# Local attention with the key corners of two heads in one block, and VectorE's order of outputs and sine products

**Profiler page.** The page is one execution under the profiler, slowest core; times in us unless marked ns, Lnnn a source line. Parts: engine busy times, 40 slices in busy tenths (PEclk is TensorE's granted clock), DMA queues, the critical chain, the costliest instruction groups (busy, mean ns, idle before and its releaser), DMA issues.

```text
span 3681.3 us, 93609 instructions
## 1 busy us (share of the span) xinstructions
PE 3410.3 (93%) x23496; PEld 2893.4 (79%) x23496; DVE 2503.1 (68%) x9367; ACT 2714.9 (74%) x6677; POOL 1763.3 (48%) x2082
## 2 busy tenths in 40 slices
PE   7999999999998799998999999999999999999996
PEld 5888888888887588877778877787787777877885
DVE  4666666666665677776777777776777767777775
ACT  5666666666676587777787777887777877778874
POOL 1000000000000676666766767666667667677662
PEclk9999999999999799999999999999999999999998
DMA  3010010000001000000000000000000000000000
GB/s 105 36 41 37 38 38 37 36 38 37 36 38 55 19 4 4 8 10 23 4 4 8 28 8 4 8 28 8 4 1 11 25 8 4 8 28 7 5 4 15
DMA packets 62376, 78.96 MB, mean 21 GB/s; under 512 B 30070, under 2 KB 41972, under 8 KB 60916
## 3 DMA queue, kind: packets, MB, share of 16 engines
q1 hardware_dynamic: 61940, 74.13, 5.9%
HBM read 24.85 MB, written 1.05 MB: 7 GB/s over the span
## 4 chain that ended last, share of the span: by engine, by line
PE 64%; DVE 12%; issue 11%; ACT 10%; ACTq 1%; POOL 1%; DMA 1%; DVEq 0%; SPq 0%; POOLq 0%
PE bank L1429 9%; PE bank L1402 9%; PE bank L1503 8%; PE bank L447 6%; PE bank L1486 6%; PE bank L1409 5%; PE bank L1313 4%; PE bank L1315 4%; PE bank L1314 4%; DVE turns L1172 3%; PE bank L1494 3%; PE bank L439 3%; ACT qk_raw L935 3%; DVE ssum L1177 2%; PE bank L1478 2%
## 5 line engine op out<-in xcount | busy, mean ns | idle before, releaser
L505 ACT ACTIVATE p_e<-s_m,row_min 128x128 f32<-128x128 f32 (+2 forms) x2560 | 953.8, 425 | 7.4 <-DVE row_min L463 2.9
L463 DVE CUSTOM_DVE_ANT_0 s_m<-bank,mask_l,q_neg 128x128 f32<-128x128 f32 (+1 forms) x1536 | 500.0, 362 | 390.2 <-PE bank L1486 359.6
L1503 PEld LDWEIGHTS bank<-v_both,p_t 128*128 128x128 f32 x4608 | 598.2, 192 | 211.4 <-issue 122.9
L521 ACT ACTIVATE p_t<-bank 128x256 f32<-128x256 f32 (+2 forms) x1024 | 463.5, 453 | 376.8 <-PE bank L1409 244.1
L1503 PE MATMUL bank<-v_both,p_t 128*128 128x65 f32 x4608 | 625.9, 272 | 119.1 <-DVE o_n L495 85.7
L771 POOL TENSOR_TENSOR rinv<-sfl,neg_half 128x8 f32<-128x8 f32 x384 | 676.0, 1760 | 0.0
L463 DVE CUSTOM_DVE_ANT_0 s_m<-bank,mask_w,sink_g 128x128 f32<-128x128 f32 (+1 forms) x1024 | 387.6, 415 | 398.4 <-PE bank L1402 397.2
L544 POOL TENSOR_TENSOR row_sink<-row_min,rows_b 128x4 f32<-128x4 f32 x256 | 51.3, 200 | 1075.4 <-DVE row_min L463 1075.4
L1486 PE MATMUL bank<-f_arena 128*128 128x256 f32 (+1 forms) x1536 | 512.6, 416 | 13.9 <-issue 13.4
L769 POOL TENSOR_TENSOR r_s<-turns 128x512 f32<-128x512 f32 x384 | 493.0, 1284 | 30.7
L1402 PE MATMUL bank<-turns 128*128 128x256 f32 (+1 forms) x1024 | 414.1, 486 | 0.2 <-issue 0.2
(11 more groups left out here) (153 smaller groups left out, 6948.1 us busy)
## 6 DMA issues: line engine op xcount, KB each, us to landing
w_stage<-wr_arena SPq DMA_DIRECT2D x40, 384.0 KB, 2.6
raw<-in_wqkv SPq DMA_DIRECT2D x7, 1536.0 KB, 6.1
w_stage<-wr_arena SPq DMA_DIRECT2D x40, 256.0 KB, 2.3
w_stage<-wg_arena SPq DMA_DIRECT2D x24, 384.0 KB, 2.6
w_stage<-wg_arena SPq DMA_DIRECT2D x24, 256.0 KB, 2.3
wo_l<-in_wo_l SPq DMA_DIRECT2D x12, 256.0 KB, 2.8
f_in<-x_cur SPq DMA_DIRECT2D x24, 128.0 KB
f_in<-x_cur SPq DMA_DIRECT2D x24, 127.0 KB
```

Source lines behind the costliest of these rows:

```text
L463: nc.vector.tensor_tensor_reduce(out=s_m[:, h % a.ring, e * w:(e + 1) * w], in0=bank[B_S[t]][:, e * w:(e + 1) * w], in1=mask, scale=scale( ...
L505: last = nc.scalar.activation(p_e[:, h % a.ring, o:o + w], s_m[:, h % a.ring, e * w:(e + 1) * w], ACT.Exp, bias=row_min[:, c:c + 1], scale ...
L521: nc.scalar.activation(p_t[:, t, 0:2 * (pad + w)].rearrange("p (e n) -> p e n", e=2)[:, :, 0:w], bank[B_T[t]][:, 0:2 * (pad + w)].rearrang ...
L1503: last = nc.tensor.matmul(o_ps(e, t), p_t[:, t, c:c + P], v_l[:, t - k, 2 * p + e, :], start=(k == 0), stop=(k == t))
```

**Starting point.**

- time, median of 3 (lowest to highest): 3684.87 us (3680.76 to 3685.86)
- the profiled execution, its time and its span: 3683.15 us, 3681.3 us
- mean granted clock of TensorE: 0.983
- busy over the span: TensorE, ScalarE, VectorE, GpSimd: 93%, 74%, 68%, 48%
- busy between 2400 and 2800 us: TensorE, ScalarE, VectorE, GpSimd: 369.59, 316.11, 293.89, 277.66 us
- idle of TensorE before the value products: 119.1 us, of it 85.7 for the normalised outputs
- the chain that ended last: PE 64%, DVE 12%, issue 11%, ACT 10%
- sine products, row sums (VectorE), a chunk of 512 columns: two in 0.75 us, 0.68 us
- key chunk, 64 x 512 (ScalarE), mean of one: 586 ns
- eviction of probabilities (ScalarE), 320 and 256 columns: 433, 375 ns

**Task.**

```python
# HEADS = 16, DIM_HEAD = 64, WINDOW = 32, float32
q, k, v = split((shift_tokens(x) @ Wqkv[i]), 3)          # heads: b h n d
q, k = l2norm(q) * q_scale, l2norm(k) * k_scale
q = q * cos * scale + rotate_half(q) * sin * scale
k = k * cos / scale + rotate_half(k) * sin / scale
# windows of 32 queries see their own window and the one before it,
# masked to keys j with i - 32 <= j <= i
sim = where(mask, -max, (q @ k2.T) * 8.0)
x = softmax(sim) @ v2 @ Wo[i] + x
a, gate = split(layernorm(shift_tokens(x)) @ W1[i] + b1[i], 2)
x = (a * gelu(gate)) @ W2[i] + b2[i] + x
```

**Modification.** Tile 1's masked scores of the two heads are laid out side by side with their corners adjacent: head 1 as [own 128, corner 32], head 0 as [corner 32, own 128]. The key arena holds a second copy of head 1's corner behind its own keys, and the mask a second, swapped form. One 128-column transpose takes both corners, its first 32 columns are evicted, and one product with v_c, a block that holds the corner values of both heads in separate columns with zeros around them, starts the accumulation of both. Two small transfers for each half batch fill v_c, and the order of the weight transfers among them changes. On VectorE the cosine product stays where it was; the sine products and the row sum follow the normalised outputs.

```diff
@@ the arena of keys, ScalarE
                     for e in range(2):
                         r = slice(HD * e, HD * e + HD)
-                        last = nc.scalar.activation(kt_l[r, 4 * z:4 * z + 4, e, ts], turned[r], ACT.Copy)
+                        last = nc.scalar.activation(kt_l[r, 4 * z:4 * z + 4, e * S + c % 2 * P:e * S + c % 2 * P + P], turned[r],
+                                                    ACT.Copy)
+                    if c % 2 == 0:
+                        last = nc.scalar.activation(kt_l[r, 4 * z:4 * z + 4, 2 * S:2 * S + LOCAL], turned[r, :, P - LOCAL:P],
+                                                    ACT.Copy)
@@ spans: width of the exponentials, columns evicted
-        A_SPANS, B_SPANS = ((0, P), (0, S)), ((0, P), (P - LOCAL, P + LOCAL))
+        A_SPANS, B_SPANS = ((P, 2 * P), (S, 2 * S)), ((P, 2 * P), (P + LOCAL, 2 * P + LOCAL))
@@ ScalarE, eviction of the probabilities
-                    nc.scalar.activation(p_t[:, t, 0:2 * (pad + w)].rearrange("p (e n) -> p e n", e=2)[:, :, 0:w],
-                                         bank[B_T[t]][:, 0:2 * (pad + w)].rearrange("p (e n) -> p e n", e=2)[:, :, 0:w],
-                                         ACT.Copy).then_inc(done.sem, 1)
+                    nc.scalar.activation(p_t[:, t, 0:n], bank[B_T[t]][:, 0:n], ACT.Copy).then_inc(done.sem, 1)
@@ SyncE, the corner values
+            def place_corners(z, it):
+
+                sp.wait_ge(lp_act.sem, lp_act.after(it * 2 + z, 5))
+                settle(sp)
+                for e in range(2):
+                    sp.dma_start(v_c[(2 - e) * LOCAL:(3 - e) * LOCAL, 4 * z:4 * z + 4, e * VW:(e + 1) * VW],
+                                 v_l[P - LOCAL:P, 0, HC * z:HC * z + HC, :].rearrange("p (q e) d -> p q e d", e=2)[:, :, e, :],
+                                 ).then_inc(v_moved[z].sem, 16)
@@ TensorE
             def tr(h):
-                t = h % 2
+                t, probs = h % 2, B.p_e[:, h % B.ring, :]
+                w = P + t * LOCAL
                 for e in range(2):
-                    for k in range(t + 1):
-                        o, c = (e * (t + 1) + k) * P, (e * (t + 1) + t - k) * P
-                        last = nc.tensor.transpose(bank[B_T[t]][:, o:o + P], p_e[:, h % B.ring, c:c + P], ident[:, :])
+                    c = 0 if e == 1 else 2 * w - P
+                    last = nc.tensor.transpose(bank[B_T[t]][:, e * P:(e + 1) * P], probs[:, c:c + P], ident[:, :])
+                if t == 1:
+                    last = nc.tensor.transpose(bank[B_T[t]][:, 2 * P:3 * P], probs[:, P - LOCAL:2 * P - LOCAL], ident[:, :])
                 return last
 
-            def pv(h):
+            def pv(h, it):
                 h %= LH
                 p, t = h // 2, h % 2
+                if t == 1:
+                    if p % (LP // 2) == 0:
+                        moved = v_moved[p // (LP // 2)]
+                        pe.wait_ge(moved.sem, moved.after(it, 32))
+                    nc.tensor.matmul(bank[B_O][:, 2 * VW:4 * VW], p_t[:, t, 2 * P:3 * P], v_c[:, p, :], start=True, stop=False,
+                                     skip_group_check=True)
                 for e in range(2):
-                    for k in range(t + 1):
-                        c = (e * (t + 1) + k) * P
-                        last = nc.tensor.matmul(o_ps(e, t), p_t[:, t, c:c + P], v_l[:, t - k, 2 * p + e, :],
-                                                start=(k == 0), stop=(k == t))
+                    last = nc.tensor.matmul(o_ps(e, t), p_t[:, t, e * P:(e + 1) * P], v_l[:, t, 2 * p + e, :],
+                                            start=(t == 0), stop=True, skip_group_check=True)
                 return last
@@ VectorE: side(i) runs ahead of the reciprocals and outputs, behind(i) after them
-                            if n is not None:
-                                project(z, n, it + ahead)
+                            if n in QK:
+                                rotate_a(z, n, it + ahead)
...
+                    def behind(i):
+
+                        s = i + e * LH
+                        for z, ahead, n, _ in events(i, not last):
+                            if n in QK:
+                                rotate_b(z, n, it + ahead)
```

More of the change, by code:

```diff
@@ L69, in block_program @@
         mask_w = sb("mask_w", [P, 384])
-        mask_l = sb("mask_l", [P, 288])
+        mask_l = sb("mask_l", [P, 288 + P + LOCAL])
         zero_b = sb("zero_b", [1, 256], BF16)
@@ L82, in block_program @@
         wv_lo = sb("wv_lo", [P, max(KV * HD, FT * P)], F32R)
-        f_arena = sb("f_arena", [P, LP * S + LP * 2 * S])
+        KW_L = 2 * S + LOCAL
+        f_arena = sb("f_arena", [P, LP * S + LP * KW_L + P])
         wo_t = f_arena[:, 0:PAIRS * DM].rearrange("p (q d) -> p q d", d=DM)
@@ L101, in block_program @@
         v_a = v_both[:, 0:2 * TT * KV * VW].rearrange("p (z t g d) -> p z t g d", z=2, t=TT, g=KV)
-        s_m = sb("s_m", [P, 4, 512])
-        p_e = sb("p_e", [P, 4, 512])
+        s_m = sb("s_m", [P, 4 * 2 * (P + LOCAL)])
+        p_e = sb("p_e", [P, 4 * 2 * (P + LOCAL)])
         p_t = sb("p_t", [P, 2, 512])
@@ L150, in block_program @@
         qt_l = f_arena[:, 0:LP * S].rearrange("p (q s) -> p q s", s=S)
-        kt_l = f_arena[:, LP * S:3 * LP * S].rearrange("p (q e s) -> p q e s", e=2, s=S)
+        kt_f = f_arena[:, LP * S:LP * S + LP * KW_L + P]
+        kt_l = kt_f[:, 0:LP * KW_L].rearrange("p (q s) -> p q s", s=KW_L)
         f_in = sb("f_in", [P, FT, DM])
@@ L158, in block_program @@
         f_g = wg_arena[:, 0:NF * FT * P].bitcast(F32).rearrange("p (j n) -> p j n", j=NF)
+        v_c = sb("v_c", [P, LP, 2 * VW])
         kv_raw = turns[:, 0:3 * KV * HD]
@@ L187, in block_program, with __init__ @@
         class Att:
-            def __init__(self, n, H, ahead, ring):
+            def __init__(self, n, H, ahead, ring, slot, swapped=False):
                 h = H // 2
-                self.H = H
+                self.H, self.swapped = H, swapped
+                self.s_m, self.p_e = (t[:, 0:ring * slot].rearrange("p (r n) -> p r n", n=slot) for t in (s_m, p_e))
                 self.ahead, self.ring = ahead, ring
@@ L208, in __init__ @@
                 self.y = sig(n + "y", h, 2)
-        A = Att("w_", GH, 2, 2)
-        B = Att("l_", LH, 3, 4)
+        A = Att("w_", GH, 2, 2, 512)
+        B = Att("l_", LH, 3, 4, 2 * (P + LOCAL), True)
         la = sig("la", 16 * 2)
@@ L240, in block_program @@
         lt_act = sig("lt_act", 4, 1)
+        v_moved = [sig(f"v_moved_{z}", 32) for z in range(2)]
         l_res = sig("l_res", 1, 1)
@@ L396, in even, with none @@
             return i % 2 == 0
-        A_SPANS, B_SPANS = ((0, P), (0, S)), ((0, P), (P - LOCAL, P + LOCAL))
-        F_RELIEF = ()
+        def none(i):
+            return False
+        A_SPANS, B_SPANS = ((P, 2 * P), (S, 2 * S)), ((P, 2 * P), (P + LOCAL, 2 * P + LOCAL))
         def span(a, first, last):
@@ L449, in att_pe, with att_dve @@
                     last.then_inc(a.y.sem, 1)
-        def att_dve(dve, a, it, where, masks, scale, floor, before, beside, sink, spans, mine):
+        def att_dve(dve, a, it, where, masks, scale, floor, before, beside, behind, sink, spans, mine):
             steps, there = where
@@ L469, in att_dve @@
                 if there(i) and mine(i):
-                    t, (pad, w) = i % 2, spans[i % 2]
+                    t, (_, n) = i % 2, spans[i % 2]
                     done = a.pt_even if i % 2 == 0 else a.pt_odd
@@ L496, in att_dve @@
                                             inv.broadcast_to([P, 4, HD]), ALU.mult).then_inc(a.o.sem, 1)
+                behind(i)
         def exponentials(act, a, it, h, there, spans):
@@ L500, in exponentials @@
                 act.wait_ge(a.transposed.sem, a.transposed.after(it, h + 1 - a.ring))
-                t, (pad, w) = h % 2, spans[h % 2]
+                w, _ = spans[h % 2]
                 for e, (_, c) in enumerate(halves_of(h % a.H)):
                     act.wait_ge(a.masked.sem, a.masked.after(it, 2 * h + e + 1))
-                    o = e * (pad + w) + pad
-                    last = nc.scalar.activation(p_e[:, h % a.ring, o:o + w], s_m[:, h % a.ring, e * w:(e + 1) * w], ACT.Exp,
-                                                bias=row_min[:, c:c + 1], scale=-1.0)
+                    o = (1 - e if a.swapped else e) * w
+                    last = nc.scalar.activation(a.p_e[:, h % a.ring, o:o + w], a.s_m[:, h % a.ring, e * w:(e + 1) * w],
+                                                ACT.Exp, bias=row_min[:, c:c + 1], scale=-1.0)
                 last.then_inc(a.exped.sem, 1)
@@ L615, in reload_qkv, with reload_wo @@
                 load_qkv(l + 1)
+            def place_corners(z, it):
[5 more added lines that the diff above has]
+                                 ).then_inc(v_moved[z].sem, 16)
+            def reload_wo(l, half, it):
+                sp.wait_ge(B.y.sem, B.y.after(it, (half + 1) * LP // 2))
+                settle(sp)
```

(79 more changed lines are left out.)

8 lines of the change are left out of this document (3 added, 5 removed).

**Predicted.** TensorE was taken to bound most of a local-layer batch, ScalarE and VectorE the steps projecting q and k. Terms: 62 + 25 + 35 - 8 = 114 us saved, so 3571 us, range 3525 to 3625.

**Outcome.** Change in run time: -0.52%.

| | before | after |
|---|---|---|
| time, median of 5 runs each (lowest to highest) | 3684.87 us (3680.76 to 3689.66) | 3663.89 us (3662.15 to 3664.97) |
| ratio, 95% interval | | 0.9948 (0.9934 to 0.9962) |
| span of the profiled execution | 3681.3 us | 3662.1 us |
| mean granted clock of TensorE | 0.983 | 0.977 |

What follows compares the result with a forecast made beforehand.

Steps and rivals of the forecast that it cites:

- The price of a pass: Six local layers, per head pair: transpose 0.105 us and value product 0.22 us removed, 130-column product costing a 65-column one; 125 us.
- what share of it reaches the end: Of TensorE's 125 us in the local layers, 62 counted in full and some 25 beside q and k projections.
- TensorE sets the pace over most of a batch: Six local layers: TensorE busy 92%, ScalarE 79%, VectorE 73%; ScalarE and VectorE set the pace in q and k projection steps.
- The forecast's own counter-case: ScalarE and VectorE pace nearly everywhere, TensorE's 125 us become idle, sums come late: about 3700 us; slower given 0.03.
- Earlier outputs: Even steps with a projection: VectorE divides before sine products and sum; some 35 of TensorE's 85.7 us wait back.
- The small costs: 96 key corner copies on ScalarE, 24 us, against about 12 us from narrower evictions, plus small value transfers; 8 us charged.
- The side: Whole kernel: the change makes it faster, chance 0.95; within 0.2% 0.02, slower 0.03.

**Why the prediction was wrong.**

The main cause: TensorE's saving is real, but in the kernel as it stands the norm and rotation of q and k on VectorE, ScalarE and GpSimd hold it back. With that side work cut to one head of eight, the shared corner blocks took the kernel from 3503.1 to 3416.6 us, 86.5 us; with it whole they took it from 3680.5 to 3658.0, 22.5 us.

- **The price of a pass was right.** The forecast took 0.105 us for the transpose that goes and 0.22 us for the value product, and the 130-column product at the price of a 65-column one. A pass of it measured 0.11 us, and three steps of the pipeline in which TensorE sets the pace and three passes go took 7.65 us instead of 7.98. The forecast took 125 us off TensorE's path over 384 pairs of heads; its busy time fell by 115 us with light side work. There 86.5 us came through, so part of it is hidden even there.
- **The step that failed is what share of it reaches the end.** "TensorE sets the pace over most of a batch" was read from 92% busy time, and of the 125 us, 62 were counted "in full" beside no projection of q and k and 25 more beside one, 87 in all. With the corner blocks alone 22 us came. Sixteen steps, eight pairs of heads, at full clock were to lose 8 x 0.325 = 2.60 us; they lost 0.34 (47.02 to 46.68) with the side work whole and 1.97 (43.45 to 41.48) with light side work. In the four steps fullest of q and k TensorE was busy for 12.12 of 12.39 us, VectorE for 11.64 and ScalarE for 11.30; with the corner blocks alone these steps took 12.64 us. TensorE's wait for the normalised outputs rose from 85.7 to 124.7 us over the kernel, and TensorE's share of the chain that ended last fell from 64% to 53%, while GpSimd's rose from 1% to 8%; with light side work TensorE has 90% of that chain. The forecast's own counter-case, that the other engines set the pace nearly everywhere and the 125 us become idle time, came nearer in its mechanism, though not in its 3700 us. The cut touched three engines at once, so these runs don't say which of them holds how much.
- **TensorE's busy share overstated how full it was.** The forecast's 92% was read as a limit. The Trainium skill, "Perfetto Trace Analysis", section "Identifying the Most-Contended Engine", says that TensorE's matmul busy share is not a good measure of how near a kernel is to its limit, and names the work done against the peak and the busy share of weight loads instead. The traces agree on the first: in the kernel before, the 306 recorded instructions of TensorE in those sixteen steps show as 44.49 busy us of 47.02 (95%), and the same 306 were done in 43.45 us with light side work. The weight loads were busy for 38.15 of the 47.02 us, 81%.
- **The clock took part of it, which the forecast did not have.** TensorE's clock stands at 1.2 or 2.4 GHz, so the time at 1.2 GHz is twice what the mean granted clock lacks of 1, times the span: 2 x (1 - 0.983) x 3681 = 125 us before and 168 us after. One dip made three steps take 9.27 us where the same steps without one take 7.65, so 1.6 us for 2 x 0.18 x 9.27 = 3.3 us at half speed. At that rate the 43 us more at half speed cost the changed kernel an estimated 21 us. Executions of one and the same kernel give a like size: with the corner blocks alone they took 3661.6 us at a mean clock of 0.975 and 3654.8 at 0.978, and with them but without GpSimd's wide reads 3657.2 at 0.977 and 3646.7 at 0.980, so 7 and 10 us for 0.003, which makes an estimated 14 to 21 us for the 0.006 of the change. With the corner blocks alone, at 0.975 to 0.978, the loss is of the same size. This is a part of what the side work takes and not a cost beside it: in the kernels with light side work the clock was 0.988 and 0.989, without the corner blocks and with them. In the four steps ahead of the dip TensorE had been busy for 10.65 of 13.45 us; it was so ahead of the steps without a dip too, so what sets one off stays open. The Trainium skill, "TensorE: Matmul & The Clock Gate", Part 1, says that the clock is gated by how busy the engine has been. The traces agree in the main: TensorE idle for 160 and 181 us went with mean clocks of 0.988 and 0.989, 271 us with 0.983, 343 and 350 us with 0.977 and 0.975; two kernels idle for 336 and 344 us had 0.980.
- **Earlier outputs: the wait fell as forecast, but its price was left out.** The forecast counted 35 us back from dividing before the sine products. With the order changed alone the wait fell from 85.7 to 39.2 us, and the kernel took 14 us less. Missed was that the order also moves more of VectorE's products beside GpSimd's rotation add, which some had met before: in four steps a cosine product went from 1.07 to 1.63 us (0.69 with no add beside it) and a pair of sine products from 0.75 to 1.82, and the steps grew from 12.39 to 14.25 us. With GpSimd's rotation add and key scaling cut to 64 of 512 columns, its wide reads, and its chain no shorter, the changed kernel took 3629.8 us instead of 3663.9, 34 us less, of which the clock (0.980 instead of 0.977) may be 7 to 10 us by the estimate above, and the new order was 20 us better than the old one (3650.3 us). With them in, the two orders with corner blocks took 3658.0 (old) and 3663.9 us (new), measured beside different runs of the kernel before, and are not told apart by their intervals.
- **Additivity failed.** The corner blocks gave 22 us alone, the order 14 us, both 21 us. The forecast added its terms as if each wait were a cost of its own.
- **The small costs were right.** No wait of TensorE for the corner values is among those that the profile lists. The 96 copies of the key corners took 0.26 us each (0.25 forecast), and the evictions went from 433 to 405 ns; ScalarE's busy time in all went from 2714.9 to 2711.4 us.
- **The side was right,** the size was not: 21 us instead of 114, and 3664 us lies above the range of 3525 to 3625.

**What to carry to other kernels.**

When an engine is over 90% busy, look at the stretches: where two others are over 90% busy as well, do not count work taken from the first. Here four such steps gave nothing back, and sixteen steps gave 0.34 of 2.60 us. A cheap way to know is to make the others' side work light in both kernels and compare again. Before an instruction of VectorE with two inputs in SBUF is moved, look at what GpSimd does at its new place; here it more than doubled in time. Compare the mean granted clock of TensorE as well: where its saved work became idle time, the clock fell from 0.983 to 0.977.

**What the runs showed of the hardware.**

- VectorE's products of two SBUF tiles beside GpSimd's 512-column add: from 0.69 to 1.63 us for the cosine product and from 0.75 to 1.82 us for the two sine products. The row sum, with one input, kept its 0.67 to 0.68 us everywhere. Within GpSimd's power on 8 columns (a span of 2.11 us) the sine products took 0.75 us as well. The Trainium skill, "SBUF — State Buffer", section "Who interferes with whom", says that a VectorE instruction with two SBUF inputs contends with a GpSimd instruction that reads SBUF. The trace agrees for the wide add. It differs for the small power, which reads SBUF too and cost the products nothing; the measurement decides.
- In float32 a pass with 130 columns cost the same 0.11 us as one with 65.
- With the side work whole, fewer passes went with more time at 1.2 GHz: the mean clock was 0.983 before and 0.975 to 0.978 in four executions with the corner blocks alone. With light side work, where TensorE had 90% of the chain, it was 0.988 and 0.989 without them and with them.
